# Mixture of experts in a decoder kernel: every expert on every token, or sorted blocks of tokens with weights fetched per block

## The edit

The shared expert stays as it was. The routed experts work on 15 blocks of 128 slots, sorted by expert: VectorE works out, from a product that ranks the tokens, a slot for each of the 1024 (token, expert) pairs of a row and the expert of each block. GpSimd scatters the rows of `x` by eight indirect DMAs to a DRAM array, SyncE loads them back sorted, TensorE transposes each block. SyncE fetches the weights of each block from DRAM by a register that it loads from the block's expert number; four buffers per lane hold them. Each block takes four 128-wide products, gelu (four 128x128 instructions with a gathered bias), and four 128-wide products. VectorE copies a block's result out of PSUM, ScalarE's queue stores four blocks at a time to DRAM, and GpSimd gathers them back by eight more indirect DMAs, which VectorE adds to `y` with the two weights. The sorted arrays are zeroed at the start. The start loads one expert instead of nine. The table of turns is new for every engine, and SyncE has one too.

```diff
+NBK = 2 * NT + E - 1
+BUFS = 4
...
 TURNS = {
...
+    "sp": [
+        11, 1, 2, 1, 3, 1, 4, 3, 1, 1, 4, 8, 1, 1, 1, 1, 2, 1, 2, 1, 4, 3, 2, 1, 4, 8, 2, 2],
...
         def experts_tensor(t):
...
+            bank = t.v.open()
+            hot = t.m.eqt[:, :, :]
+            pe.matmul(bank[:, 0:NT * E], rank_w[:, :], hot, start=True, stop=False, skip_group_check=True)
...
+            yield from turn_group(0)
+            for b in range(NBK + 1):
+                if b < NBK:
+                    if b % 4 == 1 and 4 * (b // 4 + 1) < NBK:
+                        yield from turn_group(b // 4 + 1)
+                    yield
+                    t.w(t.s[f"weights{b % BUFS}_loaded"], 16)
+                    pe.wait_ge(t.s["a_freed"], turned[b // 4])
+                    bank = t.a.open()
                     for f in range(NF):
...
+                        ins = pe.matmul(tok(bank, f), t.m.weights[b % BUFS][:, f * P:(f + 1) * P], tok(t.m.xsT, b),
+                                        start=(f == 0), stop=(f == NF - 1), skip_group_check=True)
...
+                if b >= 1:
...
+                    for f in range(NF):
+                        ins = pe.matmul(bank[:, 0:D], t.m.hid[:, k % 2, f, :],
+                                        t.m.weights[k % BUFS][:, FF + f * P:FF + (f + 1) * P],
+                                        start=(f == 0), stop=(f == NF - 1))
+                    ins.then_inc(t.s["block_filled"], 1)
...
         def experts_vector(t):
...
+            yield from t.w.step(dve.tensor_tensor(over, total, four, ALU.is_gt))
+            yield from t.w.step(dve.tensor_reduce(blocks, over, X, ALU.add))
+            yield from t.w.step(dve.tensor_tensor_scan(until, W("const", "one").to_broadcast([P, E]), blocks, 0.0, ALU.mult, ALU.add))
...
+            for b in range(NBK):
+                yield
+                dve.wait_ge(t.s["block_filled"], NBK * t.row + b + 1)
+                dve.tensor_copy(t.m.xs[:, b, :], t.ps["v"][b % 2][:, 0:D]).then_inc(t.s["block_copied"], 1)
...
         def experts_pool(t):
...
+            for n in (0, 1):
+                for i in range(NT):
+                    k = NT * n + i
+                    t.eng.indirect_dma_start(t.m.sorted_x, bass.IndirectOffsetOnAxis(ap=t.m.slots[:, k:k + 1], axis=0),
+                                             t.m.x[:, i, :], None).then_inc(t.s["scattered"], 16)
...
+            for n in (0, 1):
+                yield
+                if n == 0:
+                    t.w(t.s["sorted_stored"], 16 * 4)
+                for i in range(NT):
+                    k = NT * n + i
+                    t.eng.indirect_dma_start(t.m.ys[:, n, i, :], None, t.m.sorted_y,
+                                             bass.IndirectOffsetOnAxis(ap=t.m.slots[:, k:k + 1], axis=0))\
+                        .then_inc(t.s[f"gathered{n}"], 16)
...
+        def row_sync(t):
...
+            def load(k):
+                e = sp.value_load(m.of_block[0:1, k:k + 1], min_val=1, max_val=E)
+                sp.dma_start(m.weights[k % BUFS], experts_in[bass.DynSlice(e, 1)].rearrange("e p z -> p (e z)"))\
+                    .then_inc(t.s[f"weights{k % BUFS}_loaded"], 16)
+
+            yield
+            t.w(t.s["blocks_known"])
+            for k in range(BUFS):
+                load(k)
+            yield
+            t.w(t.s["scattered"], 16 * 2 * NT)
+            for n, (a, z) in enumerate(((0, 4), (4, NBK))):
+                sp.dma_start(m.xs[:, a:z, :], blocked(m.sorted_x[a * P:z * P, :])).then_inc(t.s[f"sorted{n}_loaded"], 16)
+            for k in range(BUFS, NBK):
+                yield
+                sp.wait_ge(t.s["block_copied"], NBK * t.row + k - BUFS + 1)
+                load(k)
```

More of the change, by code:

```diff
@@ L323, in decoder_kernel @@
         we = sb("expert_weights", [P, E + 1, 2 * FF])
+        shared_w = we[:, E, :]
+        rank_w, block_iota = sb("rank_w", [P, P]), sb("block_iota", [P, 16])
+        sorted_x = [nc.dram_tensor(f"sorted_x_{i}", (NBK * P, D), F32, kind="Internal").ap() for i in (0, 1)]
+        sorted_y = [nc.dram_tensor(f"sorted_y_{i}", (NBK * P, D), F32, kind="Internal").ap() for i in (0, 1)]
         kbd, vbd = carve(1, B, 512), carve(1, B, 512)
@@ L350, in row_buffers @@
             m.comb = own("comb", [P, NT, E + 1])
+            m.sorted_x, m.sorted_y = sorted_x[i], sorted_y[i]
+            m.weights = [we[:, BUFS * i + j, :] for j in range(BUFS)]
             m.folded = own("folded", [P, 1024])
@@ L370, in row_buffers @@
             m.e1, m.pT1 = carve(i, 2, T), carve(i, 2, 4, P)
-            again(i, 10 * T)
-            m.hid, m.combT = carve(i, 2, NF, T), carve(i, T)
+            again(i)
+            m.hid = carve(i, 2, NF, P)
+            m.hot, m.picked, m.at_e, m.hot_b = carve(i, 2, NT, E), carve(i, 2, NT, E), carve(i, NT, E), carve(i, NBK, E)
+            m.route, m.bias = carve(i, 96), carve(i, NF, NBK)
+            m.slots, m.of_block = carve(i, 2 * NT).bitcast(U32), carve(i, NBK).bitcast(U32)
+            m.of_e = carve(i, NF, NBK, E)
+            assert used[i] <= 6 * T
+            again(i, 10 * T)
+            m.xs, xsT = carve(i, NBK, D), used[i]
+            m.hid0 = carve(i, NF, T)
+            m.xsT = m.hid0.rearrange("p f t -> p (f t)")
+            m.combT = carve(i, T)
+            assert used[i] <= SCRATCH - NT * H3 * 32
+            again(i, xsT)
+            m.ys = carve(i, 2, NT, D)
             again(i)
@@ L403, in decoder_kernel @@
         shared_names = ("start_loaded cross_loaded loaded cb_loaded zeros_ready a_ready w_in_ready gate_ready "
-                        "setup_filled setup_freed setup_done stored0 stored1 stored2 stored3 "
-                        + " ".join(f"expert{k}_loaded" for k in range(E + 1)))
+                        "setup_filled setup_freed setup_done stored0 stored1 stored2 stored3 shared_loaded zeroed ")
         shared = {n: sem(n) for n in shared_names.split()}
@@ L493, in setup_vector @@
             dve.wait_ge(t.s["cross_loaded"], 16)
+            dve.wait_ge(t.s["cb_loaded"], 16)
+            dve.tensor_scalar(rank_w[:, :], cbv["band3"][:, P:2 * P], -1.0, 1.0 / P, ALU.is_lt, ALU.mult)
+            for h in range(2):
+                dve.tensor_scalar(block_iota[:, E * h:E * h + E], W("const", "iota"), float(E * h), None, ALU.add)
             rope = W("rope5", "tables", f=4, t=NT)
@@ L974, in experts_tensor @@
             ins.then_inc(t.s["v_filled"], 1)
-            hid_at = {}
-            for k in range(E + 2):
-                if k <= E:
-                    for f in range(NF):
-                        yield
-                        if f == 0 and t.row == 0:
-                            t.w(t.s[f"expert{k}_loaded"], 16)
-                        pe.matmul(t.a.open(), we[:, k, f * P:(f + 1) * P], t.m.xT[:, :], start=True, stop=True)\
-                            .then_inc(t.s["a_filled"], 1)
-                    hid_at[k] = t.a.at
-                if k == 0:
-                    yield
-                    t.w(t.s["comb_ready"])
-                    bank = t.a.open()
-                    for i in range(NT):
-                        ins = pe.transpose(tok(bank, i)[0:E + 1, :], t.m.comb[:, i, :], ident)
-                    ins.then_inc(t.s["a_filled"], 1)
-                    comb_at = t.a.at
-                if k >= 1:
-                    yield
-                    pe.wait_ge(t.s["a_freed"], hid_at[k - 1])
-                    bank = t.v.open()
-                    if k == 1:
-                        pe.wait_ge(t.s["a_freed"], comb_at)
-                        for i in range(NT):
-                            pe.matmul(tok(bank, i), tok(t.m.combT[0:E + 1, :], i), W("experts", "b2")[0:E + 1, :],
-                                      start=(i == 0), stop=False, skip_group_check=True)
-                    for i in range(NT):
-                        if i >= 1:
-                            yield
-                        for f in range(NF):
-                            ins = pe.matmul(tok(bank, i), tok(t.m.hid[:, (k - 1) % 2, f, :], i),
-                                            we[:, k - 1, FF + f * P:FF + (f + 1) * P],
-                                            start=(k > 1 and i == 0 and f == 0), stop=(i == NT - 1 and f == NF - 1),
-                                            skip_group_check=True)
-                    ins.then_inc(t.s["v_filled"], 1)
@@ new lines, in experts_tensor @@
+            for f in range(NF):
+                yield
+                if f == 0 and t.row == 0:
+                    t.w(t.s["shared_loaded"], 16)
+                pe.matmul(t.a.open(), shared_w[:, f * P:(f + 1) * P], t.m.xT[:, :], start=True, stop=True)\
+                    .then_inc(t.s["a_filled"], 1)
+            hid_at = t.a.at
+            yield
+            t.w(t.s["hot_ready"])
+            if t.row == 0:
+                pe.wait_ge(t.s["setup_done"], 1)
+            bank = t.v.open()
@@ new lines, in experts_tensor @@
+            for i in range(NT):
```

(294 more changed lines are left out.)

30 lines of the change are left out of this document (8 added, 22 removed), and 105 rows, old and new, of the table TURNS.

## What the kernel has to compute

```
def ffn(x, w1, b1, w2, b2):
    return gelu(x @ w1.T + b1) @ w2.T + b2
...
y = ffn(x, shared)
for each token: y += sum over its top 2 of 8 experts of  weight * ffn(x, expert)
# weight: softmax over the two chosen routing scores
```

## The kernel as it stood

| | |
|---|---|
| median of 3 runs | 1603.57 us (1602.56 to 1608.84) |
| profiled execution | 1595.33 us, span 1593.5 us, mean granted clock 0.93 |
| TensorE (PE) | busy 1339.7 us, 84% of the span |
| VectorE (DVE) | busy 1048.9 us, 66% |
| ScalarE (ACT) | busy 821.2 us, 52% |
| GpSimd (POOL) | busy 332.0 us, 21% |
| DMA | 30.90 MB, mean 19 GB/s |

### Its profile

One profiled execution on the slowest core, in us unless ns is written; L12 is line 12 of the kernel. 1 busy time (PEld: TensorE's weight loads), 2 busy tenths in 40 slices (PEclk: granted clock), 3 DMA queues, 4 the chain that ended last, 5 costly groups with the idle time before them and its releaser, 6 DMA issues. The chain is left out here.

```text
span 1593.5 us, 23002 instructions
## 1 busy us (share of the span) xinstructions
PE 1339.7 (84%) x8604; PEld 843.1 (53%) x8604; DVE 1048.9 (66%) x2151; ACT 821.2 (52%) x2046; POOL 332.0 (21%) x184
## 2 busy tenths in 40 slices
PE   6677769999999788889775866899989987978986
PEld 5222346676666456456531323577756654654673
DVE  5799973115887778367459998621268877845764
ACT  2555424433765456556626552444357735765664
POOL 0146632000000331032011664310000024202210
PEclk9789889999999979979987898899999998999898
DMA  6500000000000010001000000000000000000000
GB/s 252 211 0 1 0 1 27 1 1 1 2 1 1 27 27 15 1 14 28 1 27 0 0 1 0 14 14 1 1 1 2 1 1 14 21 8 14 15 14 14
DMA packets 12928, 30.90 MB, mean 19 GB/s; under 512 B 1425, under 2 KB 5905, under 8 KB 12562
## 3 DMA queue, kind: packets, MB, share of 16 engines
q1 hardware_dynamic: 8978, 23.14, 3.9%
q10 hardware_dynamic: 3840, 6.29, 1.7%
HBM read 17.89 MB, written 5.24 MB: 15 GB/s over the span
## 5 line engine op out<-in xcount | busy, mean ns | idle before, releaser
L847 POOL TENSOR_TENSOR scratch<-scratch 128x1024 f32<-128x1024 f32 x64 | 149.8, 2353 | 143.7 <-DVE scratch L813 121.6
L1026 ACT ACTIVATE scratch<-psum,w_experts 128x512 f32<-128x512 f32 x144 | 98.7, 687 | 147.3 <-PE psum L982 143.3
L573 POOL TENSOR_TENSOR rstd<-rstd,w_const 128x4 f32<-128x4 f32 x32 | 33.3, 1042 | 636.5 <-DVE rstd L561 635.8
L665 PE MATMUL psum<-scratch,w_const 128*128 128x512 f32 x256 | 142.6, 685 | 25.9 <-POOL scratch L847 25.9
L573 POOL TENSOR_TENSOR small<-small,w_const 128x16 f32<-128x16 f32 x32 | 98.5, 3081 | 309.7 <-DVE small L1558 309.7
L813 DVE TENSOR_TENSOR_SCAN scratch<-psum,scratch 128x512 f32<-128x512 f32 x128 | 149.7, 1207 | 8.9 <-ACT psum L738 8.4
L1006 PEld LDWEIGHTS psum<-expert_weights,scratch 128*128 128x128 f32 x1152 | 134.0, 192 | 17.8 <-issue 17.3
L1070 DVE SCALAR_TENSOR_TENSOR y<-psum,comb,y 128x128 f32<-128x128 f32 x128 | 36.0, 344 | 160.3 <-PE psum L1006 160.3
L982 PE MATMUL psum<-xT,expert_weights 128*128 128x512 f32 x288 | 133.5, 596 | 3.3 <-ACT scratch L1026 3.3
L1006 PE MATMUL psum<-expert_weights,scratch 128*128 128x128 f32 x1152 | 135.2, 275 | 0.9 <-DVE y L1070 0.9
L1511 ACT ACTIVATE scratch<-psum,mx 128x128 f32<-128x128 f32 x256 | 90.1, 376 | 72.9 <-DVE mx L1599 72.7
(11 more groups left out here) (226 smaller groups left out, 2937.8 us busy)
## 6 DMA issues: line engine op xcount, KB each, us to landing
scratch<-scratch ACTq DMA_DIRECT2D x48, 128.0 KB, 2.3
expert_weights<-in_expert_weights SPq DMA_DIRECT2D x9, 512.0 KB, 9.0
folded_products<-expert_weights SPq DMA_DIRECT2D x8, 512.0 KB, 2.6
folded<-folded_products SPq DMA_DIRECT2D x8, 512.0 KB, 3.3
w_local<-in_local SPq DMA_DIRECT2D x1, 3122.0 KB
scratch<-in_cross SPq DMA_DIRECT2D x1, 2624.5 KB, 12.9
x<-in_x SPq DMA_DIRECT2D x4, 256.0 KB, 3.0
out<-xT SPq DMA_DIRECT2D x4, 256.0 KB, 2.4
```

The costliest lines, as they stand in the source:

```text
L573: t.eng.tensor_tensor(v, v, W("const", "neg_half").to_broadcast([P, v.shape[1]]), ALU.pow).then_inc(t.s[done], 1)
L665: ins = pe.matmul(sum_banks[c], ident, t.m.hC[:, 2 * ((n - 1) % 2) + c, :], start=(n == 1), stop=(n == NS))
L847: t.eng.tensor_tensor(t.m.hC[:, 2 * (n % 2):2 * (n % 2) + 2, :], t.m.hs[:, n % 2], C, ALU.mult)\
L1026: act.activation(t.m.hid[:, k % 2, f, :], t.a.take(), ACT.Gelu_apprx_tanh, bias=W("experts", "b1")[:, c:c + 1]).then_inc(t.s["a_freed"], 1)
```

## Measured

Faster: a run takes 2.9% less time than it did.

The changed kernel takes 1557.14 us (median of 4, 1552.47 to 1559.79) against 1603.99 us: ratio 0.971 (95% interval 0.967 to 0.974), 46.9 us faster. The forecast was 1541 us, range 1485 to 1615.

The account below looks back on a forecast made before the run. TensorE was taken to bound the expert stages, with both lanes' products filling it. From 1603 us, 112 us of removed work less 50 us of uncovered transfer latency, weights mostly hidden, gave 1541 us, range 1485 to 1615.

Parts of the forecast that it names:

- 112 us of TensorE work removed: Expert stages: products fall from 67.2 us to 39 us a row, 28 us a row removed, 112 us in all.
- 50 us given back by the latency of the new transfers: Scatter, reload, store, gather: about 33 us a row, partly covered; 25 us per pair of rows left uncovered.
- weights mostly hidden: Block weight fetches, four in flight per lane, expected mostly hidden under 78 us of TensorE per pair of rows.
- That step of the prediction: Expert stage: expert products fill TensorE, so work taken off it is time if something else is ready to run.
- 30 for the shared expert and 113 for the blocks: TensorE work left after the change: shared expert 7.5 us a row, 15 blocks of 8 products 28.2 us a row.
- 0.235: Expert products on TensorE: us per 128x128x128 product, from 135.2 / 576, used to price the blocks.
- 14 for the transposes: TensorE work added by turning the sorted blocks: 15 transposes, at most 3.5 us a row.
- the 198 us that the prediction counted for the fetches one by one: Block weights: 30 blocks of 512 KB a pair of rows at 3.3 us each, 99 us a pair if unoverlapped.
- 18 and 3 us: Head of the transfer chain, per row: eight scatters one after another 18 us, the reload 3 us.
- The rival way to slower: Transfers queue behind weight fetches, SyncE stalls a lane: some 75 us more a pair, 1640 us; chance of slower 0.17.

## Review

### Why the prediction was right, and where its sum was off

The kernel was forecast to become faster, from 1603 to 1541 us (range 1485 to 1615), by this sum: 112 us of TensorE work removed, 50 us given back by the latency of the new transfers, weights mostly hidden. It became faster by 46.9 us, to 1557.14 us, ratio 0.971 (0.967 to 0.974).

**The main cause is the TensorE work taken off a stage that TensorE fills.** In the two expert stages TensorE had been busy for 293.7 of 300.8 us, at granted clock 1.00. The change takes 87.4 us of that away, and with three routed experts' products left out of the kernel before, and no transfer added, 61.4 us of TensorE time were worth 60 us. That step of the prediction held: what is removed there is time, nearly one for one.

**The removed work was mis-sized: 87 us, not 112.** The prediction took the experts' products before as the sum of two rows of the page, 133.5 + 135.2 = 268.7 us. The two rows overlap: where the last product of one still runs as the first of the other starts, both count that time. Counted once, the experts' products take 258.3 us before and 151.7 after. These are both expert stages, these products on TensorE alone (window, length, busy and count, clock, DMA share, GB/s), first before:

```profile
243.70:394.20 150.50, 129.22 (x720) 1.00 0.02 7
1021.70:1172.00 150.30, 129.04 (x720) 1.00 0.02 7
```

and after:

```profile
251.70:372.60 120.90, 74.97 (x560) 0.92 0.58 190
1003.80:1127.40 123.60, 76.73 (x560) 0.90 0.58 186
```

So 106.6 us went where the sum had 126 (268.7 less 30 for the shared expert and 113 for the blocks). Of the 19 us between, 10 are the double count, 7 the shared expert, which took 36.6 us, and 2 the blocks' products. These took 0.240 us each (151.7 less 36.6, over 480 products); the prediction had 0.235, which came near by luck, since the overlap is in it too: counted once, a product took 0.224 before (258.3 over 1152, a 512-wide one as four). The rest of the stages' TensorE time rose by 19 us where the sum had 14 for the transposes: the transposes took 9.6, the products that rank the tokens, which the sum did not have, 5.4, and the remainder is about what the window projection behind the stage took longer at a lower clock (its wide products 13.0 us for 8.6).

**The size of what is given back was near, its parts were not; that it came near is luck.** Predicted were 50 us of uncovered latency in scatter, reload, store and gather, 25 us for each pair of rows, a figure for which the sum had no row. In the traces 44.6 us came back: TensorE's idle time in the stages rose by 31.1 us, the cross attention ahead of them, part of which had run beside the other lane's experts, takes 9.1 us more, and everything else 4.4. Correct both, 25 us less removed and 5 us less given back, and the sum of 1541 us becomes 1561, near the 1557 measured. By taking parts away:

- Store and gather cost 30 to 33 us. Taken away alone they gave nothing clear of noise (1554.41 us), because the fixed order of steps held the place of the gather open. With lane 0's sums, norm and first window products moved ahead of lane 1's last blocks the kernel without them took 1523.97 us, 30 us less than without them in the order given and 33 less than the changed kernel; the same order with the gather took 1579.1 us. Of these two orders, the one that leaves TensorE without work in the tail is the better one as long as the gather is there: the latency is paid through the order. Whether a third order would pay less with the gather was not tried.
- The weight fetches cost 15 us: with the weights of four blocks used for all fifteen the kernel took 1542.26 us. Of the 198 us that the prediction counted for the fetches one by one most was hidden, as it expected, but the sum put the rest at nothing. TensorE waited for weights for 10.8 us in the changed kernel, over half of it (6.2 us) in the last 15 us of the two block stretches, when one lane's blocks ran alone.
- Scatter and reload, which the prediction put first in its chain at 18 and 3 us, cost 7 us or less (1549.74 us without them, not clear of noise), though the longer part of the reload alone took 7.8 us to land: TensorE waited 0.4 us for it in all, with the shared expert and the other lane's products to run.

These three were not all taken away at once, and their sum need not add up.

The gather's chain is seen in the timelines of GpSimd, TensorE and VectorE of the changed kernel (start us, length us, line). GpSimd:

```profile
335.36 0.99 POOL L1245 DMA_INDIRECT scratch<-sorted_y,scratch  x1 [46.67 <-DMA sorted_y<-scratch]
...
344.17 0.94 POOL L1245 DMA_INDIRECT scratch<-sorted_y,scratch  x1 [0.30 <-issue]
349.85 1.05 POOL L605 TENSOR_TENSOR rstd<-rstd,w_const 128x4 f32<-128x4 f32 x1 [4.73 <-DVE rstd L593]
351.08 1.07 POOL L1245 DMA_INDIRECT scratch<-sorted_y,scratch  x1 [0.19 <-issue]
```

VectorE's sum, and TensorE around it:

```profile
345.55 1.14 DVE L1218 SCALAR_TENSOR_TENSOR y<-scratch,small,y 128x128 f32<-128x128 f32 x4 [1.81 <-DMA scratch<-sorted_y,scratch]
```

```profile
346.49 1.16 PE L1082 MATMUL psum<-expert_weights,scratch 128*128 128x128 f32 x8 [0.40 <-ACT scratch L1127]
352.24 1.11 PE L616 MATMUL psum<-w_const,x 128*128 128x128 f32 x4 [4.59 <-DVE x L597]
```

In GpSimd's rows the first line is lane 0's first gather, the second its eighth, the third a step of its norm, the last lane 1's first gather. Lane 0's gathers start at 335.4 us and the eighth is issued at 344.2; lane 1's last block is done at 347.6; only then do lane 0's sums and norm end, and TensorE goes on at 352.2. The row names the norm (L597) as releaser, but the norm itself had come late because of the sums, and these because of the gather and its place in the order.

**The rival way to slower** (transfers queueing behind the weights, SyncE stalling a lane, 1640 us) did not come: the fetches cost 15 us, not the 75 a pair that it needed.

### What to carry to other kernels

Where one engine fills a stage, work taken off it is worth nearly its full length; but before rows of a trace are added up, ask whether they overlap in time, since two rows that do count the same microsecond twice. Price the work that stays as well: in a stage with gaps, unchanged products took longer than before. In a kernel with a fixed order, a latency may be paid by the steps that the order puts late to make room for it: taking the transfer away alone then measures nothing, and the wait shows under another name. Test such a latency together with the order that it would allow.

### What the runs showed of the hardware

An indirect DMA of 128 rows of 512 B holds GpSimd for about 0.96 us, gather or scatter, and the next follows 0.30 us later, so eight take 10 us to issue; the gathers landed in 2.7 us (median), the scatters in 4.5. The Trainium skill, "DMA: Bandwidth & Descriptors", section "Anatomy of one DMA", fits a GpSimd DMA as 2.0 us plus bytes over 436 GB/s, an estimate of 2.15 us for these 64 KB; the gathers have 2.7.

TensorE's clock fell behind the waits. Windows of the changed kernel, a wait for weights and the block behind it, then the tail's gap and what follows:

```profile
287.30:289.50 2.20, 0.01 (x1) 0.00 (x0) 0.29 (x1) 0.36 (x2) 1.38 (x2) 1.00 0.84 272
289.50:292.70 3.20, 3.16 (x16) 3.16 (x17) 0.00 (x0) 1.14 (x4) 0.00 (x0) 0.58 0.82 249
...
347.70:352.20 4.50, 0.00 (x0) 0.00 (x0) 3.24 (x16) 0.00 (x0) 2.12 (x2) 0.92 0.15 44
352.20:363.00 10.80, 7.26 (x17) 3.85 (x18) 4.35 (x28) 0.60 (x1) 6.75 (x7) 0.50 0.19 49
```

After 4.5 us without work the granted clock was 0.50, the 1.2 GHz level, for the next 10.8 us. So the gap cost more than its length: what stood behind it ran at about half pace (a pair of records of the wide window products took 2.08 us at 358 us and 1.12 at 367 us).

Two small VectorE instructions took over 3 us in the second lane, while GpSimd cleared three tiles from 271.36 to 274.96 us (first line: GpSimd):

```profile
271.36 1.82 POOL L1236 MEMSET scratch<- 128x2048 f32 x1
```

```profile
271.56 3.43 DVE L1186 TENSOR_SCALAR scratch<-scratch 128x8 uint32<-128x8 f32 x1
271.64 3.35 DVE L1189 TENSOR_TENSOR scratch<-scratch,block_iota 128x120 f32<-128x120 f32 x1
```

In the first lane L1186 took 0.16 us; here it ended as the last clear ended, at 275.0 us. In the second pair of rows it was lengthened in the same way, to 1.35 us, ending with the last clear at 1028.7 us, while L1183 and L1185, run during the clears just before it, took 0.29 us for two and 0.22 us for one, no longer than in the first lane. The second lane's scatters were not late through this: they stand behind the clears in GpSimd's own order, and began 0.31 us after the last one. The Trainium skill, "SBUF — State Buffer", section "SBUF: two separate sides", says that VectorE instructions of some kinds (those in a two-port mode, for one) and GpSimd instructions lock each other out of a shared port pair for a whole instruction. The trace agrees as far as L1186 ended with a GpSimd instruction, but it waited through several clears in a row; in which mode it ran no trace here shows, and no run took the clears away.
